# Four attention layers on eight cores: the first head pair projected in plain fp32, its scores ahead of the second pair's projections

## The diff under test

- The first pair's q and k are computed by eight plain fp32 matmuls straight from the loaded tiles (`w_raw`, `z_raw`); its weights are neither rounded nor split. One zero matmul of 512 columns at the start becomes one of 256, and one of 512 columns follows the projections.
- The scores of both units of pair 0 stand before the projections of pair 1. The low part of k is made in two halves, one for each batch element, so that the first unit's scores wait for the first half only.
- The loads: the second pair's weights are issued alone; identity and the first value weights wait until the second half of pair 0's weights has landed, the second value weights until pair 1's weights have.
- The first pairs' instructions are reordered on TensorE, VectorE, ScalarE and GpSimd. In the repeated part only VectorE's order changes: the second transposed copy and the value copy come ahead of the reciprocal.

```diff
@@ sync
             sp.wait_ge(w_first_loaded[0], 16)
             load_w(1)
+            sp.wait_ge(w_first_loaded[1], 16)
+            sp.dma_start(ident[:], ident_in).then_inc(ident_loaded, 16)
             load_wv(0)
+
+            sp.wait_ge(w_loaded[1], 16)
             load_wv(1)
-            sp.dma_start(ident[:], ident_in).then_inc(ident_loaded, 16)
-
-            sp.wait_ge(w_loaded[1], 16)
             load_w(2)
@@ tensor
                 if m == 1:
                     pe.wait_ge(second_split, 1)
+                    pe.wait_ge(z_split, 1 + CH)
@@ first_pieces
-                pe.wait_ge(z_split, 1)
-                pe.wait_ge(w_first_split, 1)
-                for what in "qk":
-                    for c in range(CH):
-                        terms0(dst[what], what, 0, c, 0)
-                stay_awake(LEN)
-                pe.wait_ge(w_first_split, 2)
-                for c in range(CH):
-                    pe.wait_ge(z_split, 2 + c)
-                    for what in "qk":
-                        mm = terms0(dst[what], what, 0, c, 1)
-                        if c == CH - 1:
+                for s in range(SRC):
+                    pe.wait_ge(w_first_loaded[s], 16)
+                    for i, what in enumerate("qk"):
+                        for c in range(CH):
+                            pe.wait_ge(z_loaded[s * (1 + c)], 16)
+                            at = slice(c * P, (c + 1) * P)
+                            mm = pe.matmul(dst[what][:, :, at], w_raw[:, 0, (s * 2 + i) * CH + c, :], z_raw[:, s, :, at],
+                                           start=s == 0 and c == 0, stop=s == SRC - 1, skip_group_check=True)
+                        if s == SRC - 1:
                             end(f"{what}0_0", mm)
@@ scores0
                 copied(f"q0_{m}")
-                copied(f"k0_{m}")
+                if n == 0:
+                    pe.wait_ge(first_key, 1)
+                else:
+                    copied(f"k0_{m}")
@@ order on TensorE
-            for _ in range(3):
+            for _ in range(2):
                 stay_awake(B * LEN)
+            stay_awake(LEN)
             first_pieces()
+            stay_awake(B * LEN)
+            for n in range(B):
+                scores0(n)
             piece0("q", 1)
             piece0("k", 1)
-            for n in range(B):
-                scores0(n)
             for b in range(B):
                 piece0_v(0, b)
+            piece0("q", 2)
             scores0(2)
+            scores0(3)
             pe.wait_ge(ident_loaded, 16)
             turn0(0)
-            piece0("q", 2)
             piece0("k", 2)
-            scores0(3)
             turn0(1)
@@ vector
-            def split_first(k):
...
+            def first_key_low(b):
+                dve.wait_ge(k0_hi_ready, 1)
+                ins = low(k0_lo[:, 0, b], banks[USES["k0_0"][0]][:, b * LEN:(b + 1) * LEN], ALU.mult, SCALE0, k0_hi[:, 0, b])
+                if b < B - 1:
+                    ins.then_inc(first_key, 1)
+                else:
+                    copied("k0_0", ins)
             split_z(0)
-            for k in range(SRC):
-                split_first(k)
-            for c in range(CH):
-                split_z(1 + c)
+            split_z(1)
             dve.wait_ge(col_loaded, 16)
+            copy_q0(0)
+            split_z(2)
+            for b in range(B):
+                first_key_low(b)
             split_second()
-            copy_q0(0)
-            copy_k0(0)
+            first_row_max(0)
+            first_row_max(1)
+            row_max0(1)
             copy_q0(1)
-            first_row_max(0)
             copy_k0(1)
-            first_row_max(1)
             first_recips(0)
-            first_normalize()
+            copy_v0(0, 0)
             first_recips(1)
-            row_max0(1)
-            copy_v0(0, 0)
             copy_v0(0, 1)
             recip(1, 4)
+            first_normalize()
             row_max0(2)
             copy_pt(0)
             copy_q0(2)
             row_max0(3)
+            copy_pt(1)
             recip(2, 4)
-            copy_pt(1)
             copy_k0(2)
             recip(3, 4)
             for m in range(1, PAIRS - 2):
@@
                 copy_pt(2 * m)
+                copy_v0((m + 1) // 2, (m + 1) % 2)
+                copy_pt(2 * m + 1)
                 recip(2 * m + 2, 4)
-                copy_v0((m + 1) // 2, (m + 1) % 2)
                 copy_k0(m + 2)
-                copy_pt(2 * m + 1)
                 recip(2 * m + 3, 4)
@@ scalar
             round_z(0)
-            for k in range(SRC):
-                round_first(k)
-            for c in range(CH):
-                round_z(1 + c)
             act.wait_ge(col_loaded, 16)
+            round_z(1)
+            copy_q0(0)
+            round_z(2)
+            copy_k0(0)
             round_w(1)
-            copy_q0(0)
-            copy_k0(0)
             round_wv(0)
             round_wv(1)
             copy_q0(1)
             round_w(2)
             copy_k0(1)
             exps0(0)
+            exps0(1)
             round_w(3)
             round_wv(2)
-            exps0(1)
+            copy_q0(2)
             copy_pt(0)
-            copy_q0(2)
+            exps0(2)
+            copy_k0(2)
+            copy_pt(1)
             round_wv(3)
-            copy_k0(2)
-            exps0(2)
-            copy_pt(1)
             exps0(3)
@@ gpsimd
             split_w(2)
             normalize(0)
+            normalize(1)
             split_w(3)
-            normalize(1)
             split_wv(2)
+            normalize(2)
             split_wv(3)
-            normalize(2)
             normalize(3)
```

More of the change, by code:

```diff
@@ L318, in xattn_stack @@
         final_ready = per_batch("final_ready")
-        w_first_hi = sem("w_first_hi")
-        w_first_split = sem("w_first_split")
+        first_key = sem("first_key")
         block = ctx.enter_context(nc.Block())
@@ L1568, in round_z @@
                 nc.scalar.copy(z_hi[:, s, :, at], z_raw[:, s, :, at]).then_inc(z_hi_ready, 1)
[L1570 to L1575, removed]
             def round_w(m):
```

## The computation

```python
def _L0_xattn_ref(z1ss, u1ss, Wqkv0, Wqkv1, Winj0, Winj1, Wo, bo, r_w_bias):
    # D_MODEL = 128, N_HEAD = 16, D_HEAD = 64, two chunks of 128 positions
    for i in range(2):
        h = jnp.einsum('od,bdl->bol', Wq_list[i], z1ss[:, :, s:e])
        h = h + jnp.einsum('od,bdl->bol', Wi_list[i], u1ss[:, :, s:e])
        chunks.append(h)
    q, k, v = jnp.split(jnp.concatenate(chunks, axis=2), 3, axis=1)
    rq = q + r_w_bias[None, :, :, None]
    score = jnp.einsum('bndi,bndj->bnij', rq, k) * SCALE
    prob = jax.nn.softmax(score, axis=-1)
    attn_vec = jnp.einsum('bnij,bndj->bndi', prob, v)
    attn_out = jnp.einsum('od,bdl->bol', Wo, attn_vec) + bo[None, :, None]
    x = attn_out + z1ss
    return (x - mean) * rsqrt(var + LN_EPS)
```

## The kernel as it stood

| what | value |
|---|---|
| time, median of 3 (lowest, highest) | 231.86 us (230.98, 231.94) |
| the profiled execution's own time | 231.42 us |
| span of its slowest core (all: 225.8 to 229.6) | 229.6 us |
| TensorE busy | 212.6 us, 93% |
| ScalarE, VectorE, GpSimd busy | 67%, 63%, 42% |
| first half, second half of pair 0's weights: rounding starts | 5.55, 6.95 us |
| rounding of the two context tiles starts | 7.48 us |
| first real matmul; end of pair 0's projections | 7.04; 10.56 us |
| ScalarE rounds pair 1's weights; VectorE splits them | 11.43, 1.04 us; 12.59, 1.22 us |
| copies of one q: high part, low part | 0.68, 0.74 us |
| copies of one k: high part, low part | 0.59, 0.68 us |
| GpSimd splits one pair's q and k weights | 2.38 us |
| first scores start; first values loop starts | 19.95; 31.99 us |

### Its profile

The page is one execution under the profiler, slowest core; times in us unless marked ns, Lnnn a source line. Parts: engine busy times, 40 slices in busy tenths (PEclk is TensorE's granted clock), DMA queues, the critical chain, the costliest instruction groups (busy, mean ns, idle before and its releaser), DMA issues.

```text
span 229.6 us, 5085 instructions; the slowest of 8 cores (225.8 to 229.6 us)
## 1 busy us (share of the span) xinstructions
PE 212.6 (93%) x1964; PEld 170.9 (74%) x1964; DVE 145.6 (63%) x293; ACT 154.1 (67%) x451; POOL 97.1 (42%) x97
## 2 busy tenths in 40 slices
PE   7749999999999999999999999999888999999961
PEld 3549988898988988987777878985567975556740
DVE  1344867476566854236998962438994417979973
ACT  3355898877978559413899965245796238999940
POOL 7044787696695444223357996322010200200011
PEclk9967999999999999999999999999999999999996
DMA  6985369377640000007940000000000000000000
GB/s 129 235 243 159 100 130 198 116 270 188 227 148 3 0 1 4 0 3 271 283 177 3 0 4 3 1 0 0 3 0 3 0 3 0 0 4 0 4 23 23
DMA packets 5975, 16.99 MB, mean 74 GB/s; under 512 B 832, under 2 KB 2880, under 8 KB 5312
## 3 DMA queue, kind: packets, MB, share of 16 engines
q1 hardware_dynamic: 5952, 16.68, 25.2%
HBM read 16.41 MB, written 0.26 MB: 73 GB/s over the span
## 4 chain that ended last, share of the span: by engine, by line
PE 69%; ACT 14%; DVE 9%; DMA 4%; issue 2%; POOL 1%; POOLq 0%; SPq 0%; DVEq 0%; ACTq 0%
PE ps_w L442 10%; ACT probs L1671 9%; PE ps_t L528 7%; PE ps_t L539 7%; PE ps_w L727 6%; PE ps_s L506 6%; PE ps_w L487 5%; PE ps_w L736 5%; DMA w_raw<-w_dram 4%; ACT pt L1679 4%; PE ps_w L561 3%; PE ps_t L622 3%; DVE probs L1197 2%; PE ps_s L809 2%; DVE negmax L1205 2%; PE ps_s L643 2%
## 5 line engine op out<-in xcount | busy, mean ns | idle before, releaser
L1671 ACT ACTIVATE probs<-probs,negmax 128x128 f32<-128x128 f32 (+1 forms) x128 | 46.1, 422 | 9.8 <-DVE negmax L1205 9.7
L1874 POOL TENSOR_TENSOR probs<-probs,rsum 128x1024 f32<-128x1024 f32 (+1 forms) x16 | 29.4, 1840 | 22.8 <-DVE rsum L1058 20.0
L1610 ACT ACTIVATE probs<-ps_s,negmax 128x256 f32<-128x256 f32 x64 | 29.7, 488 | 1.5 <-DVE negmax L1063 1.4
L1205 DVE TENSOR_REDUCE negmax<-probs 128x4 f32<-128x512 f32 (+1 forms) x40 | 26.6, 677 | 0.6 <-DVE q_m L1255 0.2
L622 PE MATMUL ps_t<-ident,probs 128*128 128x128 f32 x160 | 23.5, 280 | 2.0 <-ACT probs L1671 1.7
L1679 ACT COPY pt<-ps_t 128x512 f32<-128x512 f32 x40 | 22.1, 579 | 3.7 <-PE ps_t L622 3.7
L622 PEld LDWEIGHTS ps_t<-ident,probs 128*128 128x128 f32 x160 | 17.4, 140 | 9.0 <-ACT probs L1671 4.9
L442 PE MATMUL ps_w<-z_hi,w_hi 128*128 128x256 f32 x64 | 20.1, 313 | 4.2 <-DVE q_lo L1023 4.0
L1889 POOL TENSOR_SCALAR var_eps<-mv 128x1 f32<-128x1 f32 (+1 forms) x10 | 2.8, 280 | 44.1 <-DVE mv L1156 42.2
L1053 DVE TENSOR_REDUCE negmax<-ps_s 128x4 f32<-128x1024 f32 x15 | 17.8, 1215 | 4.1 <-PE ps_s L506 4.1
L1881 POOL TENSOR_TENSOR probs<-probs,rsum 128x512 f32<-128x512 f32 x16 | 16.4, 1040 | 9.1 <-DVE rsum L1233 9.1
(11 more groups left out here) (160 smaller groups left out, 520.1 us busy)
## 6 DMA issues: line engine op xcount, KB each, us to landing
m_w<-wm_dram SPq DMA_DIRECT2D x2, 2048.0 KB, 12.7
w_raw<-w_dram SPq DMA_DIRECT2D x7, 512.0 KB, 6.8
wv_raw<-w_dram SPq DMA_DIRECT2D x8, 256.0 KB, 5.0
a_w<-wa_dram SPq DMA_DIRECT2D x2, 1024.0 KB, 6.6
row<-rows_dram SPq DMA_DIRECT2D x1, 1376.0 KB, 10.8
a_w<-wa_dram SPq DMA_DIRECT2D x1, 704.0 KB, 4.3
w_raw<-w_dram SPq DMA_DIRECT2D x2, 256.0 KB, 4.8
wo<-wo_t_dram SPq DMA_DIRECT2D x1, 512.0 KB, 3.2
```

The lines of the kernel that those rows point to most:

```text
L1205: nc.vector.tensor_reduce(negmax[:, n % 4, half * heads:(half + 1) * heads], split_heads(layer, probs[:, n % 4, half * 512:(half + 1) * 51 ...
L1610: ins = nc.scalar.activation(probs[:, slot, j * LEN:(j + 1) * LEN], ps_s[:, n % 2, h, it * LEN:(it + 1) * LEN], ACT.Exp, bias=negmax[:, sl ...
L1671: ins = nc.scalar.activation(part, part, ACT.Exp, bias=negmax[:, n % 4, j:j + 1], scale=1.0, accum_out=psum_row[:, n % 4, j:j + 1] if laye ...
L1874: nc.gpsimd.tensor_tensor(pv, pv, rsum[:, n % 4, first:4].unsqueeze(2).broadcast_to(list(pv.shape)), ALU.mult).then_inc(probs_ready, 1)
```

## On the chip

Faster: a run takes 1.0% less time than it did.

| | before | after |
|---|---|---|
| time, median | 231.85 us | 229.0 us |
| after / before | | 0.9895, 95% interval [0.9873, 0.9916] |
| the profiled execution's own time | 231.42 us | 230.46 us |
| spans of its cores | 225.8 to 229.6 us | 224.4 to 228.7 us |
| core 5, the slowest before | 229.6 us | 225.7 us |

The change is faster by 1.05% of 231.85, which is 2.4 us. The medians lie 2.85 us apart, but the ratio leaves out the executions over 1.5% above the fastest of their kernel: 262.51 us before, 256.98 and 232.09 us after. The median lies inside the stated range, at its upper end, and the gain is less than half of the 5.2 us that were forecast.

The account below looks back on a forecast made before the run. Just-landed weights, then TensorE's lower clock, were taken to bound the kernel. Reaching the value projections 6.1 us earlier, less about 0.9 us taken back, gave net about 5.2 us: 226.6 us expected, range 225.0 to 229.2.

Parts of the forecast that it names:

- Idle, then half clock, bounds the head: Head: TensorE stands still from about 10.5 to 14.5 us, then the second pair's 24 matmuls take 5.49 us at 0.50 speed.
- Scores open near 11.0 us, and the value projections start 6.1 us earlier, near 16.1 us: Head: fp32 matmuls end near 9.2 us, scores open near 11.0 instead of 20.0, the state of 22.2 comes at 16.1.
- 0.9 us taken back by the third pair's weights: Behind the value projections: weights landing hardly before 16.5 us, a late GpSimd split and held ScalarE cost about 0.9 us.
- What core 5 saves, the kernel saves: Whole kernel: whatever the head saves, net about 5.2 us, should reach the end.
- TensorE has no idle time behind the head, so all of it reaches the end: Behind the head: TensorE has no idle time from 20 us to 97 us and beyond, so the head's saving reaches the end.
- The rival named in the forecast: Head: chained loads land 3 us later, the clock falls again, 2 x 2.6 us lost, about 232.5 us; chance of slower 0.03.

## Review

### Why the prediction was wrong: the right head, read from one core, and two losses behind it

The measured gain of 2.4 us (ratio 0.9895, interval [0.9873, 0.9916]) comes from a shorter head on the cores that had been the slowest, and above all from the granted clock of TensorE, which in the profiled execution no longer falls there. Before, TensorE stood idle for 2.3 to 4.3 us while the second pair's weights came, and on six of eight cores the clock then went to half for 3.4 or 6.8 us. With four zero matmuls added to the kernel before, and nothing computed earlier, the clock stayed up and the ratio was 0.9909 [0.9883, 0.9936], nearly the whole gain. Fp32 projections and earlier scores shorten the head further: the latest start of the first values (the first matmul on values, which ends the head) was 31.2 us with the zero matmuls and 29.3 us with the change, in one traced execution of each. Little of that reaches the end: behind the head a reordered line costs 0.68 us, and late weights up to 3.5 us more on single cores.

The steps of the forecast, one by one:

- **Idle, then half clock, bounds the head.** Right, and it was the main cause. On core 5, the slowest of the trace before and the one the forecast was read from, the clock was 0.50 from 14.5 to 20 us before and 1.00 after. This is as the Trainium skill has it in "TensorE: Matmul & The Clock Gate", section "Part 1: The HAM clock gate": "the default state is throttled, and activity releases the throttle". The trace agrees where the clock fell: the second pair's 24 matmuls took 5.49 us after idle time and 3.34 us (13.60 to 16.94, with a wait of 0.21 us at the end) in the new order. Idle times of 2.27 and 2.40 us on two other cores did not bring it down.
- **Scores open near 11.0 us, and the value projections start 6.1 us earlier, near 16.1 us.** Too much by 0.9 us on core 5: they started at 16.94 us instead of 22.14, 5.2 us earlier. The eight fp32 matmuls ran at the pace assumed (two stretches of 1.97 us), but a wait of 0.60 us for the context tiles, which the sum does not have, stood between them; they ended at 10.1 us, where 9.2 was forecast (5.6 and 3.4 add up to 9.0). So scores opened 0.65 us late, at 11.65 us. They took 1.95 us instead of 2.19, and the projections behind them 3.34 us instead of 2.86.
- **0.9 us taken back by the third pair's weights.** About right in size, on that core, and only in part by the path described. The weights landed at 16.89 us (the forecast: hardly before 16.5) and ScalarE was held in that wait, as forecast. But their split on GpSimd ended at 20.4 us, before the value projections did. What held TensorE was the copy of the second pair's k, which stands behind the rounding of these weights on ScalarE: its low part ended at 19.25 us, and TensorE waited 0.66 us for it in the middle of the value projections. These took 3.9 us instead of 3.1, and 0.2 us came back behind them. In all, the first values started at 28.75 us instead of 33.34, a gain of 4.6 us where 5.2 were forecast.
- **What core 5 saves, the kernel saves.** Wrong, and one of the two steps that failed. The time is that of the slowest core in each execution. Core 5 was the slowest because its clock had fallen for 6.8 us; cores 0 and 3 had no fall, and their heads became shorter by 0.5 and 0.1 us only. Over the eight cores the latest start of the first values moved from 33.3 to 29.3 us, so 4.0 us. That new limit is the third pair's load: where it lands after 16.8 us, first values follow 11.9 us later.
- **TensorE has no idle time behind the head, so all of it reaches the end.** Wrong, the other step. That there was none before is right; the forecast took the stretch behind the head (from the first values to the last attention copy of layer 0) as fixed.
  - First, the changed order of VectorE in the repeated part puts a reciprocal behind a copy that waits 1.62 us for a transpose; normalisation and the split of value weights on GpSimd come later, and TensorE loses 0.68 us. With that order alone put into the kernel before, the stretch grew from 65.11 to 65.8 us on all eight cores and the kernel was slower by 0.38% [0.21, 0.55]. With the old order put back into the changed kernel it was 65.1 us again on seven cores, and the ratio to the kernel before 0.9834 [0.9811, 0.9856]. This line of the diff was described and never priced.
  - Second, the weight loads form a chain of their own that did not move with TensorE. Before, the sixth pair's weights landed at 33.2 to 44.4 us and were late on one core only, by 0.5 us. After the change they landed at 37.9 to 44.1 us, while the first values had moved from 29.5 to 33.3 us down to 27.5 to 29.3 us. So they were late on two cores, which lost 2.1 us each; on one of them the last pair's weights were late too, for another 1.4 us. With the 1376 KB of row constants moved behind the weights that loss was gone on every core.

The sum for the profiled execution closes with these terms: first values, stretch, and 131.1 us from the last attention copy to the end. The slowest core before: 33.34 + 65.11 + 131.1 = 229.6 us. The slowest after: 28.26 + 69.27 + 131.1 = 228.6 us, measured 228.7. Without late loads in the stretch the slowest would be core 3 with 226.2 us. Of the 18 executions of the change behind the ratio, 14 have a slowest core of 226.3 to 227.7 us and four of 228.2 to 229.4 us. How much of the median late loads cost is not settled: with the row constants moved the ratio was 0.9867 [0.9841, 0.9894], which isn't apart from the change's.

The rival named in the forecast was that the chained loads land 3 us later, TensorE idles and its clock falls again, for 232.5 us (its own terms, 3 us and twice 2.6 us on top of 226.6, would add up to 234.8). In the traced execution that didn't occur: the longest gap between 10 and 75 us on core 5 was 0.7 us. Its other half did in a small way: the loads, chained behind one another, are what bounds the new head. Holding more of them back, so that the third pair's weights travel alone, brought these in by 16.2 us on every core, but later weights then landed late, the stretch grew to 65.9 to 67.1 us on five cores, and the ratio (0.9884 [0.9854, 0.9913]) isn't apart from the change's.

### What to carry to other kernels

When cores run the same program, read all of them before pricing a shift: a saving on the slowest core counts only down to the next one, and that one may be held by something else (here a load, there a clock). Before paying for a reordered start, test whether a few matmuls on zeros in the gap already give the gain; they cost time of their own where they outlast the gap (1.1 us on one core here). When one engine is moved earlier, look for what does not move with it: a chain of loads that landed just in time, and every reordered line in a loop, whose price is read at the instruction that now stands behind a longer wait.

### What was not expected of the hardware

Whether the clock falls differed between cores that ran the same instructions. In the profiled execution of the kernel before, idle gaps of TensorE of 2.27 and 2.40 us left it up and one of 2.50 us was followed by 3.4 us at 0.50. Gaps of 3.76 and 3.97 us were followed by 6.8 us at 0.50, the longest gap, 4.26 us, by 3.4 us. The length of the gap alone does not tell what it costs.

The same load takes very different times on different cores. In the profiled execution of the change the third pair's 512 KB landed between 14.94 and 17.46 us, 4.7 to 6.5 us after their issue, and the sixth pair's between 37.94 and 44.11 us, 10.0 to 12.6 us after theirs.
